# B and C rows spread by DMA over DRAM, drive products split between VectorE and GpSimd, in an eight-step Mamba kernel

## The edit

The projection's B and C rows come once instead of three times; the step's 32 rows are stored to DRAM and read back with each row repeated for 128 partitions, into `Bb` (one buffer) and `Cb` (two). All spreading by TensorE, the bf16 parts and the remainders go away. Of the 12 drive products GpSimd makes pieces 2, 4 and 10, in SBUF (`dB`), and the decays of those pieces are written by ScalarE into the PSUM buffer `psB`; VectorE makes the other nine, in `psB`, from `Bb` and a copy of dt * u in PSUM (`psV`) that ScalarE writes. Normalising moves from GpSimd to VectorE (with the norm weight in it), folding of weights from VectorE to GpSimd except for the first layer. Both halves use one `psY`, and the slots of several operations move: for the next step TensorE's `rms` is at slot 3, both `in_x` at 4, `in_z` and `x_proj` at 6 and `dt_proj` at 8.

```diff
-C_SLOTS = {9: (0, 1), 10: (2, 3), 11: (4, 5)}
-C_OUT = {8: (0, 1), 9: (2, 3), 10: (4, 5)}
-SUM_SLOTS = {1: (0,), 2: (1,), 5: (2,), 6: (3,), 7: (4, 5), 8: (6,), 9: (7,), 10: (8,), 11: (9,)}
+PRING = 2
+POOL_PIECES = (2, 4, 10)
+DVE_PIECES = tuple(i for i in range(NP) if i not in POOL_PIECES)
+NPOOL, NDVE = len(POOL_PIECES), len(DVE_PIECES)
+DECAYS = {0: (3,), 1: (2, 5), 2: (6,), 3: (4, 7), 4: (8, 9), 9: (10, 11), 10: (NP,), 11: (NP + 1,)}
+SUM_SLOTS = {1: (0,), 2: (1,), 4: (2,), 5: (3,), 6: (4,), 7: (5,), 9: (6,), 10: (7,), 11: (8, 9)}
...
         dtu = sb("dtu", [P, 2, NH, T])
+        Bb = sb("Bb", [P, NS, T])
         Cb = sb("Cb", [P, 2, NS, T])
         dA = sb("dA", [P, RING, max(SIZES), T])
+        dB = sb("dB", [P, PRING, max(SIZES), T])
         hs = sb("hs", [P, HRING, max(SIZES), T])
...
+            def spread(f):
+                t0 = first_needed(f)
+                sp.wait_ge(proj_evac, f * NU + U_XP + 1)
+                sp.dma_start(dram["bc"][f], F[0:BC, :]).then_inc(rows_stored, 16)
+                sp.wait_ge(rows_stored, 16 * (f + 1))
+                for g in range(NG):
+                    n0, n = STARTS[g], SIZES[g]
+                    if f >= 1:
+                        if NG + g in POOL_PIECES:
+                            sp.wait_ge(pdrive_done, pdrives(f - 1, NG + g))
+                        else:
+                            sp.wait_ge(drive_done, drives(f - 1, NG + g))
+                    sp.dma_start(Bb[:, n0:n0 + n, :],
+                                 dram["bc"][f:f + 1, n0:n0 + n, :].broadcast_to([P, n, T])).then_inc(b_in[g], 16)
+                    if f >= 2:
+                        sp.wait_ge(z_done, (f - 2) * NP + NG + g + 1)
+                    sp.dma_start(Cb[:, f % 2, n0:n0 + n, t0:],
+                                 dram["bc"][f:f + 1, NS + n0:NS + n0 + n, t0:].broadcast_to([P, n, T - t0])
+                                 ).then_inc(c_in[f % 2][g], 16)
             weights(0)
-            for dst, src in ((sel[:], dram["sel"]), (eye[:], dram["eye"])):
-                sp.dma_start(dst, src).then_inc(sel_in, 16)
+            sp.dma_start(eye[:], dram["eye"]).then_inc(eye_in, 16)
...
-            def normalise(f):
-                pool.wait_ge(rstd_ready, f + 1)
-                nc.gpsimd.tensor_tensor(xn[:, DC - 1:], seq(f), rs[:], ALU.mult).then_inc(xn_ready, 1)
             def times_u(f, h):
                 pool.wait_ge(proj_evac, f * NU + U_DT + h + 1)
+                if f >= 2:
+                    pool.wait_ge(v_ready, (f - 2) * NH + h + 1)
                 nc.gpsimd.tensor_tensor(dtu[:, f % 2, h], dt[:, f % 2, h], u[:, f % 2, h],
                                         ALU.mult).then_inc(dtu_ready, 1)
+            def drive(U, i):
+                h, n0, n = PIECES[i]
+                k = pdrives(U, i) - 1
+                pool.wait_ge(b_in[i % NG], 16 * (U + 1))
+                pool.wait_ge(dtu_ready, U * NH + h + 1)
+                if k >= PRING:
+                    before = (k - PRING) // NPOOL * NP + POOL_PIECES[(k - PRING) % NPOOL]
+                    pool.wait_ge(scan_done, before + 1)
+                nc.gpsimd.tensor_tensor(dB[:, k % PRING, 0:n], Bb[:, n0:n0 + n, :],
+                                        dtu[:, U % 2, h:h + 1, :].broadcast_to([P, n, T]),
+                                        ALU.mult).then_inc(pdrive_done, 1)
             def gate(U, h):
                 t0 = first_needed(U)
                 t0 = first_needed(U)
                 if h == 0:
-                    pool.wait_ge(proj_evac, U * NU + U_C + i + 1)
+                    pool.wait_ge(c_in[U % 2][i], 16 * (U // 2 + 1))
...
+            def fold(l):
+                pool.wait_ge(front_in[l], 16 * 2)
+                nc.gpsimd.tensor_tensor(cw[:, l], ip[:, l, 0:DI].unsqueeze(1).broadcast_to([P, DC, DI]), cw[:, l],
+                                        ALU.mult).then_inc(folded, 1)
...
             for U in range(STEPS):
                 f = U + 1
                 for i in range(NP):
-                    if U > 0 and i == 1:
-                        gate(U - 1, 1)
+                    if i == 0:
+                        drive(U, 2)
+                    if i == 1:
+                        if U > 0:
+                            gate(U - 1, 1)
+                        drive(U, 4)
+                    if i == 5 and U % B == 0 and U // B + 1 < L:
+                        fold(U // B + 1)
+                    if i == 8:
+                        gate(U, 0)
+                        drive(U, 10)
                     if f < STEPS:
-                        if i == 2:
-                            normalise(f)
                         if i == 9:
                             times_u(f, 0)
-                    if U > 0 and i == 4:
-                        times_u(U, 1)
+                        if i == 10:
...
-            def next_part(f, j):
-                rows = BC * (2 - j)
-                act.wait_ge(res_ready, f * 2 + j + 1)
-                nc.scalar.activation(part[0:rows, f % 2, :], res[0:rows, :], ACT.Copy).then_inc(part_written, 1)
...
-            def c_out(f, g):
-                t0 = first_needed(f)
-                n0, n = sum(SIZES[:g]), SIZES[g]
-                act.wait_ge(proj_done, f * NU + U_C + g + 1)
-                nc.scalar.activation(Cb[:, f % 2, n0:n0 + n, t0:],
-                                     psPP[:, 0:n * (T - t0)].rearrange("p (n t) -> p n t", t=T - t0),
-                                     ACT.Copy).then_inc(proj_evac, 1)
+            def drive_input(U, h):
+                act.wait_ge(dtu_ready, U * NH + h + 1)
+                if U > 0 or h > 0:
+                    act.wait_ge(drive_done, drives(U, NG - 1) if h else drives(U - 1, NP - 1))
+                nc.scalar.activation(psV[:, 0:T], dtu[:, U % 2, h], ACT.Copy).then_inc(v_ready, 1)
...
             def decay(U, i):
                 h, n0, n = PIECES[i]
                 l = U // B
-                if U * NP + i >= RING:
-                    act.wait_ge(scan_done, U * NP + i - RING + 1)
-                if n0 == 0:
-                    act.wait_ge(proj_evac, U * NU + U_DT + h + 1)
+                act.wait_ge(proj_evac, U * NU + U_DT + h + 1)
+                if i in POOL_PIECES:
+                    act.wait_ge(scan_done, U * NP + i - 1)
+                    dst, ready = flat(psB[i % 2], n), pdA_ready
+                    nc.scalar.activation(dst[:, :, 0:1], nil[:, 0:n], ACT.Copy)
+                else:
+                    k = drives(U, i) - 1
+                    if k >= RING:
+                        before = (k - RING) // NDVE * NP + DVE_PIECES[(k - RING) % NDVE]
+                        act.wait_ge(scan_done, before + 1)
+                    dst, ready = dA[:, k % RING, 0:n], dA_ready
                 for m in range(n):
                     a = (l * NH + h) * NS + n0 + m
-                    last = nc.scalar.activation(dA[:, i % RING, m, 1:T], dt[:, U % 2, h, 1:T], ACT.Exp,
-                                                scale=A[:, a:a + 1])
-                last.then_inc(dA_ready, 1)
+                    last = nc.scalar.activation(dst[:, m, 1:T], dt[:, U % 2, h, 1:T], ACT.Exp, scale=A[:, a:a + 1])
+                last.then_inc(ready, 1)
+            def fin_square(j):
...
-            def fold(l):
-                dve.wait_ge(front_in[l], 16 * 2)
-                norm = ch[:, l, CH_NORM:CH_NORM + 1]
-                nc.vector.scalar_tensor_tensor(cw[:, l], ip[:, l, 0:DI].unsqueeze(1).broadcast_to([P, DC, DI]), norm,
-                                               cw[:, l], ALU.mult, ALU.mult)
-                nc.vector.tensor_scalar(ip[:, l, DI:2 * DI], ip[:, l, DI:2 * DI], norm, None, ALU.mult).then_inc(folded, 1)
-            def remainder(f, j):
-                rows = BC * (2 - j)
-                dve.wait_ge(part_written, f * 3 + j + 1)
-                nc.vector.tensor_tensor(res[0:rows, :], (F if j == 0 else res)[0:rows, :], part[0:rows, f % 2, :],
-                                        ALU.subtract).then_inc(res_ready, 1)
+            def normalise(f):
+                dve.wait_ge(rstd_ready, f + 1)
+                l = f // B
+                nc.vector.scalar_tensor_tensor(xn[:, DC - 1:], seq(f), ch[:, l, CH_NORM:CH_NORM + 1], psP[U_RMS][:, 0:T],
+                                               ALU.mult, ALU.mult).then_inc(xn_ready, 1)
...
             def drive(U, i):
                 h, n0, n = PIECES[i]
-                if n0 == 0:
-                    dve.wait_ge(dtu_ready, U * NH + h + 1)
-                dve.wait_ge(B_ready, U * NP + i + 1)
-                bank = psB[i % 2][:, 0:n * T].rearrange("p (n t) -> p n t", t=T)
-                nc.vector.tensor_tensor(bank, bank, dtu[:, U % 2, h:h + 1, :].broadcast_to([P, n, T]),
-                                        ALU.mult).then_inc(dbu_done, 1)
+                dve.wait_ge(b_in[i % NG], 16 * (U + 1))
+                dve.wait_ge(v_ready, U * NH + h + 1)
+                if U * NP + i >= 2:
```

(176 more changed lines are left out.)

77 lines of the change are left out of this document (34 added, 43 removed).

## The computation

```python
xi = jax.nn.silu(conv.transpose(0, 2, 1))
xdbl = jnp.einsum('bse,fe->bsf', xi, xp_w)
dt, Bm, Cm = jnp.split(xdbl, [DR_, DR_ + DS_], axis=-1)
dt = jax.nn.softplus(jnp.einsum('bsr,er->bse', dt, dtp_w) + dtp_b)
A = -jnp.exp(A_log)
dA = jnp.exp(dt[..., None] * A)
dBu = dt[..., None] * Bm[:, :, None, :] * xi[..., None]
...
    h = da * h + dbu
    return (h, jnp.einsum('bes,bs->be', h, c))
...
y = ys.transpose(1, 0, 2) + xi * Dp
y = y * jax.nn.silu(z)
return jnp.einsum('bse,de->bsd', y, op_w)
```

## Baseline

| what | before |
|---|---|
| median of 3 runs | 537.16 us (533.91 to 537.16) |
| the profiled execution | 536.65 us, span of its slowest core 534.9 us |
| busy in the span, PE / DVE / ACT / POOL | 444.0 / 407.6 / 306.7 / 259.9 us |
| busy from 355 us on, PE / DVE / ACT / POOL | 158.37 / 106.47 / 68.88 / 52.20 us |
| chain that ended last, largest shares | PE 25%, DVE 3% |
| DMA | 10.93 MB in all, mean 20 GB/s |

### Its profile

How to read it: one execution, slowest core, us unless ns; L and a number is a source line. 1 busy time by engine, 2 the same in 40 slices (tenths; PEclk the granted TensorE clock), 3 DMA queues, 4 the chain that set the end, 5 groups by cost and what they waited for, 6 DMA issues and landing times. The chain is left out here.

```text
span 534.9 us, 5934 instructions; the slowest of 8 cores (529.2 to 534.9 us)
## 1 busy us (share of the span) xinstructions
PE 444.0 (83%) x2062; PEld 288.5 (54%) x2062; DVE 407.6 (76%) x426; ACT 306.7 (57%) x648; POOL 259.9 (49%) x184
## 2 busy tenths in 40 slices
PE   2749789988699899698998897386989989999887
PEld 1426455555465455355565565264656557665565
DVE  1029799998979999989899999997446654567644
ACT  4487368568368668657857858620354443363434
POOL 0115367757647757656666656655033332342120
PEclk9958799999799999989999999989999997999989
DMA  7920000000000000000000000000500000000000
GB/s 183 313 77 2 0 0 2 0 1 1 0 2 0 1 0 2 0 1 1 0 1 0 0 1 1 1 1 0 197 0 1 0 2 0 1 1 0 1 1 21
DMA packets 5542, 10.93 MB, mean 20 GB/s; under 512 B 900, under 2 KB 3176, under 8 KB 5416
## 3 DMA queue, kind: packets, MB, share of 16 engines
q1 hardware_dynamic: 5512, 10.54, 6.4%
HBM read 10.28 MB, written 0.26 MB: 20 GB/s over the span
## 5 line engine op out<-in xcount | busy, mean ns | idle before, releaser
L190 POOL TENSOR_TENSOR hs<-hs,Cb 128x960 f32<-128x960 f32 (+1 forms) x96 | 182.4, 1904 | 122.7 <-DVE hs L401 122.7
L401 DVE TENSOR_TENSOR_SCAN hs<-dA,psB 128x960 f32<-128x960 f32 x96 | 184.9, 1926 | 2.1
L549 PE MATMUL psY<-hs,eye 128*128 128x320 f32 (+1 forms) x512 | 150.3, 432 | 5.9 <-POOL hs L190 5.9
L305 ACT ACTIVATE dA<-dt,A 128x319 f32<-128x319 f32 x256 | 120.5, 548 | 5.8 <-DVE hs L401 5.7
L549 PEld LDWEIGHTS psY<-hs,eye 128*128 128x128 f32 x512 | 95.6, 196 | 40.6 <-POOL hs L190 9.1
L391 DVE TENSOR_TENSOR psB<-psB,dtu 128x960 f32<-128x960 f32 x96 | 99.0, 1031 | 20.4 <-PE psB L520 20.2
L520 PE MATMUL psB<-part,sel 96*128 96x320 bf16 (+2 forms) x336 | 54.2, 281 | 43.9 <-DVE hs L401 41.1
L520 PEld LDWEIGHTS psB<-part,sel 96*128 96x128 bf16 x336 | 30.5, 101 | 76.5 <-DVE hs L401 59.4
L754 POOL TENSOR_TENSOR pr<-pr,rinv 128x512 f32<-128x512 f32 x32 | 33.5, 1047 | 72.4 <-DVE rinv L1229 72.4
L291 ACT ACTIVATE Cb<-psP 128x960 f32<-128x960 f32 (+3 forms) x48 | 40.4, 841 | 22.5 <-PE psP L520 22.5
L1090 ACT ACTIVATE pr<-at_S,nmax 128x256 f32<-128x256 f32 x64 | 29.7, 473 | 26.4 <-DVE nmax L1223 26.4
(11 more groups left out here) (160 smaller groups left out, 531.3 us busy)
## 6 DMA issues: line engine op xcount, KB each, us to landing
cw<-in_cw SPq DMA_DIRECT2D x4, 512.0 KB, 9.0
ip<-in_ip SPq DMA_DIRECT2D x4, 256.0 KB, 8.0
wq<-in_wq SPq DMA_DIRECT2D x2, 512.0 KB, 8.4
wo<-in_wo SPq DMA_DIRECT2D x2, 512.0 KB, 11.3
sel<-in_sel SPq DMA_DIRECT2D x1, 768.0 KB, 7.4
Wop<-in_op SPq DMA_DIRECT2D x4, 128.0 KB
wk<-in_wk SPq DMA_DIRECT2D x1, 512.0 KB, 9.8
wv<-in_wv SPq DMA_DIRECT2D x1, 512.0 KB, 10.9
```

The lines of the kernel that those rows point to most:

```text
L190: nc.gpsimd.tensor_tensor(hs[:, (U * NP + i) % HRING, 0:n, t0:], hs[:, (U * NP + i) % HRING, 0:n, t0:], Cb[:, U % 2, n0:n0 + n, t0:], ALU. ...
L305: last = nc.scalar.activation(dA[:, i % RING, m, 1:T], dt[:, U % 2, h, 1:T], ACT.Exp, scale=A[:, a:a + 1])
L401: nc.vector.tensor_tensor_scan(hs[:, (U * NP + i) % HRING, 0:n].rearrange("p n t -> p (n t)"), dA[:, i % RING, 0:n].rearrange("p n t -> p ...
L549: last = nc.tensor.matmul(psY[h][:, t0:T], eye[:], hs[:, (U * NP + i) % HRING, m, t0:], start=(n0 + m == 0), stop=(n0 + m == NS - 1))
```

## Expected

GpSimd (35.2 us a step) and VectorE (some 34) were to be nearly level, GpSimd later; with waits, 37 us. Sum: 6 x (42.5 - 37) + 2 x (42.5 - 35) = 48 us gained, less 5: 494 us, range 476 to 512.

## Measured

The kernel now needs 1.5% more time.

| | before | after |
|---|---|---|
| median (lowest to highest) | 537.16 us (533.91 to 537.97) | 549.25 us (541.95 to 569.96) |
| ratio to before, 95% interval | 1 | 1.0152 (1.0104 to 1.0200) |
| profiled execution, spans of the eight cores | 529.2 to 534.9 us | 532.7 to 547.2 us |
| mean granted clock of TensorE, eight cores | 0.949 to 0.965 | 0.854 to 0.910 |

The kernel became 1.5% slower, where 8% faster was forecast.

A forecast was written before the change was run, and what follows sets the result against it.

The forecast's parts named there:

- The step that failed: Each step's in-order waits between GpSimd, ScalarE's decays in PSUM and the scans: something like 2 us, giving 37 us a step.
- The split of the drives: In each step, three drives of 1.142 us leave VectorE, 3.4 us; GpSimd gains three products of 2.221 us, 6.7 us.
- the way to the other side: Row-repeating transfers to 128 partitions reach only some 100 GB/s, 52 us a step, 617 us whole; chance of slower 0.04.
- the 5 us that were given: At the first steps the rows share the DMA queue with the later weights: 5 us lost once.

## Review

### Why the prediction was wrong

The forecast was 494 us; the kernel took 549.25 us in the median (537.16 before), and 1.52% more than before by the ratio, which is some 545 us.

- **The main cause: one in-order wait.** The change moved TensorE's row of squares for the next step (`rms`) from slot 2 to slot 3, behind the sum over states of piece 1, and put two drive products ahead of the GpSimd product that this sum needs. VectorE, which now normalises, waited for it: 19.9 us in 240 us on the slowest core, 28.9 us in all seven steps, and up to 8.0 us at a time. With `rms` moved back by one slot alone, the kernel ran at 0.9679 of the time before (median 521.48 us), and the wait was 1.4 us in 240 on the quickest core. So this slot is worth some 25 us (1.0152 - 0.9679 = 4.7% of 537). With all drives put back on VectorE and `rms` left where it was, the product of piece 1 came earlier, the wait was 0.4 us, and the kernel ran at 0.9689 (520.64 us). With both edits it ran at 0.9733 (interval 0.9660 to 0.9805), no better than with one.
- **The step that failed** is the one that sized the waits: "In-order waits between GpSimd, ScalarE's decays in PSUM and the scans will cost something like 2 us a step". On the slowest core VectorE idled for 59.9 of 240 us, or 10 us in 40, and a step took 43 us where 37 was forecast. The forecast had counted the busy time of each engine, but had not followed the queue from the residual to normalising, and its list of waits does not name this one. The diff gives the order of the queues; in the traces it took 3.1 us from the residual's start to normalising before and 7.4 us after, in one step of each.
- **The work was sized rightly.** VectorE was forecast to have 34 us a step: 31.31 of 40 us, in a step of 43 us, is 33.7 us. GpSimd was forecast at 35.2 us: between 75 and 315 us it was busy for 188.7 of 240 us, or 34 us in a step of 43 to 44 us. But GpSimd, forecast to be the bound, still waited for VectorE (35.2 us in 240): neither engine was the bound, the chain between them was.
- **The split of the drives earned nothing.** It was booked at 3.4 us a step. With `rms` back in its slot VectorE was busy for 193 to 203 of 240 us on the eight cores, and with all drives back on it as well for 218 to 224, and yet the ratios can't be told apart: 0.9679 (0.9636 to 0.9721) with the split, 0.9733 (0.9660 to 0.9805) without. What the split took off VectorE came back as waits that are not seen with all drives on it: for the copy of dt * u in PSUM, the decays in PSUM and GpSimd's drives. In eight steps 3.4 us are 27 us, about what is left between 521 and 494 us. That the sizes agree is arithmetic; that the split gains nothing was measured.
- **Also missed: TensorE's clock.** "TensorE loses all spreading, but is not the bound" held for its work, not for its time: on the slowest core it was the busiest engine, 190.8 of 240 us, against 188.7 for GpSimd and 180.1 for VectorE. The mean granted clock was 0.949 to 0.965 on the eight cores before and 0.854 to 0.910 after, and the sums over states, which stand in the chain, took 429 to 432 ns a matmul before and 492 to 515 ns after. With nine matmuls a step whose result nobody reads put into its waits the clock was 0.914 to 0.932, the ratio fell from 1.0152 to 1.0042, some 6 us, and the steps became even. It is the smaller part, and was measured only with the late `rms`; with the early one the same matmuls gave 0.9845 (0.9707 to 0.9983), no gain.
- **DMA was as forecast, in the main.** The bursts ran at 258 to 286 GB/s in the slices of the span that they filled, and a step's rows took 43% of the DMA engines' time, some 18 us, where 17 was forecast. The 100 GB/s of the way to the other side came from no row, and nothing here shows it. Waits for rows of B after the first drive were 11.7 us on the slowest core, most of it in the first step. With the C traffic of six steps left out and `rms` early, the ratio was 0.9639, against 0.9679 with it. The first scan began 7.5 us later on the slowest core (37.9 for 30.4 us) and some 5 us later on the fastest, near the 5 us that were given.
- **What stays between 521 and 494 us** is a second mis-sizing of the same term. With `rms` early the quickest core still waited, in 240 us, 12.0 us for the sums ahead of `yg`, 10.8 us for ScalarE's copy of dt * u in PSUM, 3.9 us for the output projection and 7 us in smaller ones: 5.6 us in each step of some 40, where 2 were allowed; and its steps took 37.2 to 41.0 us, where 37 was forecast. No run took one of these waits away by itself. Why single cores wait far longer for B than others is open: 18.1 against 6.2 us with `rms` early, 18.5 against 6.3 with the extra matmuls too. Nor was it tried whether a later slot of normalising on VectorE would have hidden the main wait.

### What to carry to other kernels

When a change takes work off the busiest engine, the time that comes back can be bounded by the chain of hand-overs, and not by the next engine's busy sum: for each operation whose slot moves, list what now stands ahead of it in its in-order queue, and what that waits for. Here one slot was worth some 25 us of 545. If two unlike edits give the same gain, run both together before either is called the cause; and if the gains don't add, look in the traces which waits each removed and how busy the first engine then is, since either one shared wait or a new bound can be the reason. Ask of a split of work too what it costs in hand-overs: here moving three drives of twelve to another engine gained nothing.

### What the runs showed of the hardware

With work taken from TensorE, the rest of its work ran slower: 429 to 432 ns a matmul of the sums over states before, 492 to 515 ns after, and 466 to 473 ns with the nine extra matmuls a step. Windows of the slowest core after the change (columns: stretch, length, busy time of TensorE, its weight loads, VectorE, ScalarE, GpSimd, granted clock, DMA share, GB/s):

```profile
90.00:94.00 4.00, 0.91 (x3) 0.50 (x2) 2.94 (x3) 2.44 (x6) 3.41 (x3) 0.72 1.00 277
...
98.00:102.00 4.00, 0.55 (x2) 0.45 (x2) 1.53 (x1) 0.00 (x0) 4.00 (x3) 0.50 0.02 9
102.00:106.00 4.00, 4.00 (x8) 2.07 (x7) 0.00 (x0) 0.00 (x0) 3.83 (x2) 0.50 0.00 0
...
110.00:114.00 4.00, 4.00 (x14) 2.73 (x13) 3.00 (x4) 3.98 (x9) 2.37 (x2) 0.81 0.00 0
```

After some microseconds in which TensorE did little (0.91 us of 4 from 90 us on), the granted clock fell to 0.50, which is 1.2 of 2.4 GHz, and in the busy window from 102 us on only 8 matmuls fit in 4 us, where 14 fit at 0.81. The stretch lies on the step's chain, ahead of normalising. The Trainium skill, on the page "TensorE: Matmul & The Clock Gate", section "What's actually happening", says that the slow clock is the default and that activity releases it; the trace agrees.

The level 0.81 is not one of the two: this core was held at it in stretches of up to 38 us between 65 and 226 us, while the fastest core of the same run showed 1.00 and 0.50 in turn. The Trainium skill, on the same page, section "Seeing it yourself", gives a third state of 13/16 for all four cores of a half of the chip once three of them run dense matmuls; 13/16 is 0.8125, and the level seen agrees. The extent does not: of the four cores of this half (4 to 7) only 6 and 7 showed the level, while 4 and 5, like the other half, showed 1.00 and 0.50 alone. In the profiled executions of the kernel before and of the six experiments no core showed it, and no run here shows what sets it off. The two cores that were held at it had the longest spans of the run, 543.6 and 547.2 us.

With 5.2 MB of spread rows a step for each of eight cores, VectorE's and GpSimd's operations nearly kept their durations before and after: 1.142 and 1.162 us for a drive, whose operands had changed places between SBUF and PSUM, 2.221 and 2.219 us for a product by C. The traffic into SBUF is not seen in them.
